# A finer timetable for chains and preparations, and one PSUM bank for the sums of two groups of heads

## What was changed

Every step of the preparations gets a place of its own in tables for batches 0 to 4 (the rest share one list); the chains have tables for batches 0, 1 and 7 and one list for the others, in which the chain now ends at 43.74 and not at 38.4. The 16 builds of the first batch's stacks, the 8 folds of the experts' weights (before: 3.6 to 7.1, one each half slot) and the stack loads are placed one by one too.

```diff
-    (-18.0, "load_x"), (-15.5, "stats_a"), (-15.0, "norm_a"), (-14.1, "ht_a"), (-13.4, "q_mm"), (-13.1, "k_mm"),
-    (-12.9, "split_rest"), (-12.6, "split_mid"), (-12.5, "split_low"), (-12.2, "store_parts"), (-6.4, "v_mm"),
+    (-18.95, "load_x"), (-17.27, "stats_a"), (-16.39, "norm_a"), (-15.19, "ht_a"), (-13.78, "q_mm"), (-13.34, "k_mm"),
+    (-13.07, "split_rest"), (-12.33, "split_mid"), (-11.37, "split_low"), (-10.17, "store_parts"), (-9.12, "v_mm"),
...
+    1: [
+        (-38.8, "load_x"), (-16.05, "stats_a"), (-14.3, "norm_a"), (-13.6, "ht_a"), (-12.31, "q_mm"), (-12.3, "k_mm"),
...
-    (23.9, "heads_all"), (24.4, "attn_mm"), (24.9, "res_a"), (25.4, "stats_b"), (25.9, "norm_b"),
...
-    (37.9, "share"), (38.4, "share_t")]
+    (23.8, "heads_all"), (24.55, "attn_mm"), (25.05, "res_a"), (25.3, "stats_b"), (25.85, "norm_b"),
...
+    (38.54, "stats_d"), (40.12, "norm_d"), (41.19, "moe_t"), (42.16, "gate"), (42.81, "share"), (43.74, "share_t")]
...
+STACKS_OF = {
+    1: [
+        -9.5, -8.7, -5.61, -5.53, -5.33, -5.04, -4.52, -3.95, -3.83, -3.83, -1.61, -0.35],
...
+BUILDS_AT = [
+    -10.8, -10.2, -8.25, -7.45, -4.12, -3.18, -3.16, -3.04, 0.03, 0.73, 0.86, 1.98, 2.2, 2.67, 3.59, 3.61]
+FOLDS_AT = [1, 3.4, 3.95, 5.12, 5.69, 6.36, 9.55, 10.37]
...
-    add(3.3, "tables", 0)
+    add(-1.1, "tables", 0)
...
-            add(max(block_at(b, 0) - 1.5, first - 5.0), "share_row", b, e)
-            add(first - (1.3 if e > 0 else 0.8), "x_share", b, e)
+            add(max(block_at(b, 0) - 1.15, first - 4.65), "share_row", b, e)
+            add(first - (1.65 if e > 0 else 1.15), "x_share", b, e)
```

```diff
-            add(base + HG * g + LAG + 4.92, "head_out", b, g)
-            add(base + HG * g + LAG + 5.4, "head_t", b, g)
+        for c in range(COUPLES):
+            add(base + HG * (2 * c + 1) + LAG + 4.77, "head_out", b, c)
+            add(base + HG * (2 * c + 1) + LAG + 5.5, "head_t", b, c)
...
-                if j == 0 and (b > 0 or g > 0):
-                    pe.wait_ge(S["heads_t_s"], at(b, g, GROUPS))
+                c, sub = g // 2, g % 2
+                if j == 0 and sub == 0 and (b > 0 or g > 0):
+                    pe.wait_ge(S["heads_t_s"], at(b, c, COUPLES))
                 for r in range(HG):
-                    last = mm(ps[32 * r:32 * r + DH + 1, BANK_PV, :], v_aug[:, b % 2, j, head(g, r), :],
-                              probs[:, s % 2, r, :], start=(j == 0), stop=(j == NT - 1), tile_position=(0, 32 * r))
+                    cell = (r // 2 * COUPLES + c) * 2 + r % 2
+                    values = v_aug[:, b % 2, j, cell, SUM_ROWS * sub:SUM_ROWS * sub + 2 * SUM_ROWS]
+                    last = mm(ps[32 * r:32 * r + 2 * SUM_ROWS, BANK_PV, :], values, probs[:, s % 2, r, :],
+                              start=(sub == 0 and j == 0), stop=(sub == 1 and j == NT - 1), tile_position=(0, 32 * r))
```

More of the change, by code:

```diff
@@ L20 @@
 GROUPS = HEADS // HG
+COUPLES = GROUPS // 2
+SUM_ROWS = DH + 1
 EXPERTS, HID = 8, 512
@@ L60 @@
 PREPARE = [
-    (-18.0, "load_x"), (-15.5, "stats_a"), (-15.0, "norm_a"), (-14.1, "ht_a"), (-13.4, "q_mm"), (-13.1, "k_mm"),
-    (-12.9, "split_rest"), (-12.6, "split_mid"), (-12.5, "split_low"), (-12.2, "store_parts"), (-6.4, "v_mm"),
-    (20.0, "load_skip")]
-CHAIN = [
-    (23.9, "heads_all"), (24.4, "attn_mm"), (24.9, "res_a"), (25.4, "stats_b"), (25.9, "norm_b"),
[L66 to L70, removed]
-    (37.9, "share"), (38.4, "share_t")]
@@ new lines @@
+    (-13.07, "split_rest"), (-12.33, "split_mid"), (-11.37, "split_low"), (-10.17, "store_parts"), (-9.12, "v_mm"),
+    (20, "load_skip")]
+PREPARE_OF = {
+    0: [
+        (-18, "load_x"), (-15.5, "stats_a"), (-15, "norm_a"), (-14.1, "ht_a"), (-13.4, "q_mm"), (-13.1, "k_mm"),
+        (-12.9, "split_rest"), (-12.6, "split_mid"), (-12.5, "split_low"), (-12.55, "v_mm"), (20, "load_skip")],
+    1: [
+        (-38.8, "load_x"), (-16.05, "stats_a"), (-14.3, "norm_a"), (-13.6, "ht_a"), (-12.31, "q_mm"), (-12.3, "k_mm"),
+        (-11.87, "split_rest"), (-11.75, "split_mid"), (-10.76, "split_low"), (-10.4, "store_parts"), (-8.53, "v_mm"),
+        (20, "load_skip")],
+    2: [
+        (-22.4, "load_x"), (-20.25, "stats_a"), (-18.3, "norm_a"), (-17.35, "ht_a"), (-13.57, "q_mm"),
+        (-12.55, "k_mm"), (-10.42, "split_rest"), (-10.03, "split_mid"), (-9.9, "split_low"), (-9.41, "store_parts"),
+        (-7.43, "v_mm"), (20, "load_skip")],
+    3: [
+        (-25.5, "load_x"), (-22.66, "stats_a"), (-21.39, "norm_a"), (-20.7, "ht_a"), (-17.81, "q_mm"),
+        (-17.44, "k_mm"), (-14.41, "split_rest"), (-13.88, "split_mid"), (-11.94, "split_low"),
+        (-11.13, "store_parts"), (-5.62, "v_mm"), (20, "load_skip")],
+    4: [
+        (-27.05, "load_x"), (-21.75, "stats_a"), (-17.35, "norm_a"), (-17.11, "ht_a"), (-16.72, "q_mm"),
+        (-14.76, "k_mm"), (-14.68, "split_rest"), (-13.45, "split_mid"), (-12.82, "split_low"),
+        (-10.29, "store_parts"), (-5.86, "v_mm"), (20, "load_skip")]}
@@ new lines @@
+CHAIN = [
+    (23.8, "heads_all"), (24.55, "attn_mm"), (25.05, "res_a"), (25.3, "stats_b"), (25.85, "norm_b"),
+    (26.45, "lora_t"), (27.2, "route"), (27.65, "outer"), (27.9, "outer_t"), (28.95, "lora_mm"), (28.99, "stats_bo"),
+    (29.39, "res_b"), (29.99, "stats_c"), (32.48, "norm_c"), (33.59, "wkv_t"), (33.74, "delta"), (33.95, "mix_k"),
+    (34.76, "wkv_k"), (35.13, "mix_v"), (35.26, "wkv_v"), (35.41, "mix_r"), (35.85, "wkv_r"), (36.05, "wkv_num"),
+    (36.33, "wkv_gate"), (36.81, "wkv_mul"), (37.67, "wkv_out"), (37.71, "stats_co"), (38.41, "res_c"),
+    (38.54, "stats_d"), (40.12, "norm_d"), (41.19, "moe_t"), (42.16, "gate"), (42.81, "share"), (43.74, "share_t")]
@@ new lines @@
+CHAIN_OF = {
+    0: [
+        (23.55, "heads_all"), (24.1, "attn_mm"), (24.25, "res_a"), (24.5, "stats_b"), (25.5, "norm_b"),
+        (26.55, "lora_t"), (26.85, "route"), (27.2, "outer"), (28.2, "outer_t"), (29.35, "lora_mm"),
+        (29.6, "stats_bo"), (30.25, "res_b"), (30.8, "stats_c"), (32.05, "norm_c"), (32.45, "wkv_t"),
+        (32.55, "delta"), (33.19, "mix_k"), (33.24, "wkv_k"), (33.59, "mix_v"), (34.29, "wkv_v"), (34.79, "mix_r"),
+        (35.24, "wkv_r"), (35.54, "wkv_num"), (36.23, "wkv_gate"), (36.78, "wkv_mul"), (38.18, "wkv_out"),
+        (38.33, "stats_co"), (39.54, "res_c"), (39.99, "stats_d"), (40.88, "norm_d"), (40.94, "moe_t"),
+        (41.82, "gate"), (42.34, "share"), (44, "share_t")],
+    1: [
+        (24, "heads_all"), (24.09, "attn_mm"), (24.52, "res_a"), (25.69, "stats_b"), (26.23, "norm_b"),
+        (27.35, "lora_t"), (27.73, "route"), (27.86, "outer"), (29.09, "outer_t"), (29.48, "lora_mm"),
+        (31.15, "stats_bo"), (31.35, "res_b"), (31.42, "stats_c"), (34.32, "norm_c"), (34.98, "wkv_t"),
+        (35.05, "delta"), (35.45, "mix_k"), (35.53, "wkv_k"), (35.54, "mix_v"), (35.83, "wkv_v"), (36.42, "mix_r"),
+        (37.48, "wkv_r"), (37.49, "wkv_num"), (38.02, "wkv_gate"), (38.43, "wkv_mul"), (39.22, "wkv_out"),
+        (39.44, "stats_co"), (39.51, "res_c"), (40.49, "stats_d"), (40.77, "norm_d"), (41.48, "moe_t"),
+        (41.68, "gate"), (41.77, "share"), (42.73, "share_t")],
+    7: [
+        (24, "heads_all"), (24.85, "attn_mm"), (25.5, "res_a"), (25.9, "stats_b"), (26.75, "norm_b"),
+        (27.35, "lora_t"), (28.4, "route"), (29.1, "outer"), (29.4, "outer_t"), (30.6, "lora_mm"), (31.3, "stats_bo"),
+        (32.4, "res_b"), (32.4, "stats_c"), (33.2, "norm_c"), (34, "wkv_t"), (34.05, "delta"), (34.7, "mix_k"),
+        (34.9, "wkv_k"), (35.1, "mix_v"), (35.8, "wkv_v"), (36.8, "mix_r"), (37, "wkv_r"), (37.2, "wkv_num"),
+        (37.25, "wkv_gate"), (38.1, "wkv_mul"), (38.7, "wkv_out"), (39.15, "stats_co"), (40.05, "res_c"),
+        (40.65, "stats_d"), (41.3, "norm_d"), (42, "moe_t"), (42.85, "gate"), (43.4, "share"), (43.86, "share_t")]}
@@ L80 @@
 SUMS = [
-    (MOE_AT + 16.36, "expert_sum"), (MOE_AT + 17.1, "yt"), (MOE_AT + 17.4, "stats_do"), (MOE_AT + 17.9, "res_d")]
+    (MOE_AT + 16.36, "expert_sum"), (MOE_AT + 17.3, "yt"), (MOE_AT + 17.5, "stats_do"), (MOE_AT + 18.5, "res_d")]
 STACK_DMAS = 2 * len(SLOTS)
-STACKS_AT, STACKS_EVERY, STACKS_EVERY_FIRST = -9.9, 0.4, 0.7
+STACKS_AT, STACKS_EVERY = -9.9, 0.4
+STACKS_OF = {
+    1: [
+        -9.5, -8.7, -5.61, -5.53, -5.33, -5.04, -4.52, -3.95, -3.83, -3.83, -1.61, -0.35],
+    2: [
+        -8.2, -6.46, -6.31, -6.27, -6.07, -5.17, -4.76, -4.72, -3.06, -2.5, -2.26, -1.12],
+    3: [
+        -10.9, -10.76, -10.32, -7.05, -5.55, -4.93, -4.53, -4.47, -4.34, -3.57, -2.62, -0.48],
+    4: [
+        -9.7, -8.4, -8.15, -8.01, -6.49, -5.94, -5.23, -4.85, -3.92, -3.44, -2.72, -0.94]}
@@ L107, in make_plan @@
     add(-15.2, "select", 0)
-    add(3.3, "tables", 0)
+    add(-1.1, "tables", 0)
     for e in range(EXPERTS):
-        add(3.6 + 0.5 * e, "fold", 0, e)
-    for k, name in enumerate(("fold_gate", "b1_rows", "bias_out", "centre")):
-        add(7.8 + 0.3 * k, name, 0)
+        add(FOLDS_AT[e], "fold", 0, e)
```

(81 more changed lines are left out.)

## The computation

```python
# 1. attention, 16 heads of 8, with a bias that falls linearly with distance
scores = einsum('bhid,bhjd->bhij', q, k) / sqrt(8) - abs(i - j) * 0.5 ** h
out = softmax(scores) @ v ; f = out @ out_w.T + out_b
# 2. linear layer plus 8 rank-8 experts, weighted by a softmax router
f = x @ base_w.T + base_b + einsum('bsr,erd,bse->bsd', x @ lora_A, lora_B, gating) * 2
# 3. WKV: two recurrences along the tokens
den = den * td + exp(k_t) ; num = num * td + exp(k_t) * v_t
f = (sigmoid(r) * num / (den + 1e-8)) @ Wo.T
# 4. 8 experts of 128 -> 512 -> 128, all computed, weighted by a top-2 softmax
h = relu(x @ W1[e] + b1[e]) ; f = mean_e((h @ W2[e] + b2[e]) * mask[e])
```

## The kernel as it stood

| profiled execution | us |
|---|---|
| its own time | 1086.06 |
| its span in the trace | 1084.3 |
| PE busy, whole span | 986.8 |
| PE busy in 0 to 300 us | 230.4 |
| PE busy in 300 to 900 us | 584.9 of 600 |
| PE busy in 900 us to the end | 171.6 |
| DVE / ACT / POOL busy, whole span | 623.7 / 594.9 / 477.7 |

### Profiler output for the unedited kernel

The page is one execution under the profiler, slowest core; times in us unless marked ns, Lnnn a source line. Parts: engine busy times, 40 slices in busy tenths (PEclk is TensorE's granted clock), DMA queues, the critical chain, the costliest instruction groups (busy, mean ns, idle before and its releaser), DMA issues.

```text
span 1084.3 us, 13925 instructions
## 1 busy us (share of the span) xinstructions
PE 986.8 (91%) x4176; PEld 363.1 (33%) x4176; DVE 623.7 (58%) x2076; ACT 594.9 (55%) x1148; POOL 477.7 (44%) x871
## 2 busy tenths in 40 slices
PE   6887877668899999999999999999999999989997
PEld 2221222123233332333333433333233333444443
DVE  2568565794685657666776568566766562234100
ACT  4547655544566655765575556656465555444332
POOL 5225544642554454644564356445444544232110
PEclk8979887885999999999999999999999999999999
DMA  2312310010112110221112101201100111110110
GB/s 58 114 38 70 104 49 15 26 43 19 49 31 76 32 49 31 55 65 49 30 50 54 50 26 39 70 31 40 40 21 2 39 40 31 30 39 11 41 48 10
DMA packets 42306, 46.46 MB, mean 43 GB/s; under 512 B 7804, under 2 KB 31599, under 8 KB 40879
## 3 DMA queue, kind: packets, MB, share of 16 engines
q1 hardware_dynamic: 42230, 45.57, 15.4%
HBM read 37.40 MB, written 7.73 MB: 42 GB/s over the span
## 4 chain that ended last, share of the span: by engine, by line
PE 69%; DVE 16%; issue 4%; ACT 3%; SPq 3%; POOL 3%; DMA 2%; POOLq 0%; DVEq 0%; ACTq 0%
PE ps L795 64%; DVE biased L1120 5%; PE ps L806 2%; SPq L440 1%; DVE mixed L1197 1%; PE ps L920 1%; DVE normed_do L1087 1%; DVE x_res L1087 1%; DMA k_stack<-qk_parts_dram 1%; DVE den L1205 1%; PE ps L902 1%; DVE num L1209 1%; ACT probs L709 1%; DVE stats_do L1077 1%; DVE x_attn L1087 1%
## 5 line engine op out<-in xcount | busy, mean ns | idle before, releaser
L1120 DVE CUSTOM_DVE_ANT_0 biased<-ps,band 128x512 bf16<-128x512 f32 x512 | 329.9, 683 | 212.5 <-PE ps L795 212.2
L617 POOL TENSOR_TENSOR probs<-probs,near 128x128 f32<-128x128 f32 x512 | 244.9, 486 | 356.4 <-ACT probs L709 349.8
L709 ACT ACTIVATE probs<-ps 128x512 f32<-128x512 f32 x512 | 277.4, 596 | 49.0 <-PE ps L795 48.3
L765 ACT ACTIVATE hidden<-ps 128x512 f32<-128x512 f32 x256 | 152.6, 596 | 237.3 <-PE ps L795 237.0
L795 PE MATMUL ps<-hidden,w 128*128 128x512 f32 x512 | 280.0, 629 | 0.0
L795 PE MATMUL ps<-x_share,w 128*128 128x512 f32 x512 | 263.1, 595 | 0.3 <-POOL x_share L628 0.2
L795 PE MATMUL ps<-q_stack,k_stack 62*128 62x512 bf16 x512 | 165.2, 399 | 18.8 <-ACT probs L709 17.3
L795 PE MATMUL ps<-k_stack,q_stack 60*128 60x512 bf16 x512 | 163.8, 401 | 15.7 <-DVE maxima L1120 14.9
L795 PE MATMUL ps<-probs,v_aug 128*9 128x512 f32 x1024 | 143.4, 634 | 3.2 <-POOL probs L617 3.2
L795 PEld LDWEIGHTS ps<-hidden,w 128*128 128x128 f32 x512 | 82.3, 188 | 148.7 <-issue 100.2
L795 PEld LDWEIGHTS ps<-x_share,w 128*128 128x128 f32 x512 | 90.3, 190 | 81.9 <-issue 80.4
(11 more groups left out here) (233 smaller groups left out, 970.5 us busy)
## 6 DMA issues: line engine op xcount, KB each, us to landing
x_row<-shares SPq DMA_DIRECT2D x64, 256.0 KB, 3.5
qk_parts_dram<-qk_parts SPq DMA_DIRECT2D x84, 64.0 KB
q_stack<-qk_parts_dram SPq DMA_DIRECT2D x42, 128.0 KB
k_stack<-qk_parts_dram SPq DMA_DIRECT2D x42, 128.0 KB
w<-in_w SPq DMA_DIRECT2D x16, 256.0 KB, 4.3
x_in<-in_x SPq DMA_DIRECT2D x8, 256.0 KB, 4.7
q_stack<-max_parts SPq DMA_DIRECT2D x128, 2.0 KB
x_skip<-in_x SPq DMA_DIRECT2D x8, 256.0 KB, 3.0
```

The lines of the kernel that those rows point to most:

```text
L617: pool.tensor_tensor(block_, block_, near[:, head(g, r), :], ALU.mult).then_inc(S["near_done"], 1)
L709: act.activation(probs[:, step % 2, r, :], ps[:, BANK_EXP[v % 2], :], ACT.Exp, scale=SLOPES[head(step // NT, r)]).then_inc(S["exp_done"], 1)
L765: act.activation(hidden[:, n % 2, :], ps[:, bank_of_block(k), :], ACT.Relu).then_inc(S["hidden_s"], 1)
L1120: dve.tensor_tensor_reduce(biased[:, u % 4, :], ps[:, bank_of_max(UNITS * b + u), :], band[:, (NT - 1 - i) * P:(NT - 1 - i) * P + SEQ], 1. ...
```

## Forecast, written ahead of the run

TensorE was taken to bound the kernel from 300 us on, and before that nothing, with engines waiting for one another. The sum was 1083 - 10 - 2 - 15 - 2, about 1054 us, between 1030 and 1077.

## Measured

Run time went down by 5.2%.

After the change the kernel takes 1026.04 us (median of four runs, 1025.25 to 1028.14), against 1083.08 us for the kernel before beside it: a ratio of 0.948, 95% interval 0.946 to 0.949, or 57 us less. The profiled span fell from 1084.3 to 1024.8 us, by 59.5 us: the profiled execution of the kernel before, at 1086.06 us, was 3 us above its median, so that a stretch of its trace can be up to 3 us longer than usual.

A forecast was written before the change was run, and what follows sets the result against it.

The forecast's parts named there:

- The step that failed: Mainly first 300 us: new places win 15 us, a fifth of TensorE's 70 idle us, as it stays under-used there.
- The folds in a row: In the first 300 us: 2.09 us of products and 0.61 us of copying each, about 20 us; spreading hides the copies.
- the wait of 7.8 us for the stacks of batch 1: In the first 300 us: this wait for stack loads should shrink as well, with no separate size given.
- The shared bank: Transposes of the sums: half of 32 transposing steps go, saving about 10 us of work and 2 us of waiting.
- The steady stretch: The 600 us after the first 300, with 15 us of TensorE idle time: 2 us won from the longer chains.
- The tail: The rest of the run after the steady stretch, with 13 us of TensorE idle time: nothing won.
- The rival: Before the experts at 46: TensorE waits some 4 us for shares in each of eight batches, about 1091 us; slower: chance 0.07.

## Looking back

### Why the prediction was wrong in size

The kernel became faster, as forecast, but by 57 us and not by 29, and the 1026.0 us lie below the forecast range of 1030 to 1077.

**The main cause** is the new places of the chains of batches 0 and 1, whose steps begin at slots 24 and 40, most of them before the experts of batch 0 run beside the attention. With only these two lists put back the kernel took 1059.7 us, 33.6 of the 57 us; batch 0's list alone is worth 20.9. With all new places but the sum bank as before it took 1036.8 us, 46.1 less than before. With only the old preparations and stack loads of batches 2 to 4 put back the kernel lost 12.2 us, and with only the old sum bank 10.8; the three losses add up to 56.6 us, but they need not be additive, as the bank's 5.7 us with the old places show.

**The step that failed** is "I give the new places 15 us, a fifth of the idle time, because TensorE stays under-used there and its clock with it". The new places alone gave 46.1 us. By the traces, in which VectorE's row maxima, four to a slot, mark the slots (one execution of each kernel, that of the kernel before about 3 us slow), the stretch up to slot 48 shrank by 37.6 us; the shared bank alone gave 7.2 there and the places alone 33.4. Two things were wrong in the step.

First, the clock was taken as given, but it changed with the waits. With the old chains put back, slots 24 to 48 took 36.7 us more (the stretch ahead of them took 5.3 less): TensorE idled 20.3 us longer, and its busy time was 16.4 us longer for nearly the same products (576 against 559), at a mean clock of 0.80 and not 0.90. Of the two levels, 1.2 GHz held for about 64 us there and about 25 us after the change. The Trainium skill, "TensorE: Matmul & The Clock Gate", section "What's actually happening", describes a default that is throttled and that activity releases; the trace agrees in that the clock rose to 0.90 as idle time fell from 42.5 of 160.2 us to 22.2 of 123.5. By that rule fewer stops mean fewer slow products. A share of the idle time alone leaves out the 16.4 us.

Second, the idle time was looked for in the wrong place. The folds in a row and the wait of 7.8 us for the stacks of batch 1 were named, both before slot 24. Up to there the kernel won 3.6 us: TensorE's waits for the folds' copies, those of its weight loads included, fell from 4.3 to 1.0 us, but attention begins at 41.6 us and not at 28.6, with VectorE waiting for two loads (19.7 and 6.8 us) ahead of its first row maximum. "2.09 us of products" was also a price at the lower clock; two such products take 1.12 us later in the same trace. The statement that TensorE works 45 to 47 of 60 us and VectorE 36 to 40 before 300 us holds for the two windows named with it, but not for the one between them, where VectorE was the busier:

```profile
180.00:240.00 60.00, 43.55 (x239) 14.62 (x235) 47.08 (x145) 31.04 (x59) 33.02 (x60) 0.86 0.12 32
```

What stood in slots 24 to 48 was, in part, engines in front of a step whose input another engine was still making: with the old chains ScalarE waited 5.3, 4.6 and 3.7 us before three normalizations, exponentials behind them, against 2.3 us before one after the change. With the three normalizations of each of the two chains, and the steps right behind them, put 0.3 to 0.6 slots later in the otherwise old chains, 7.4 of the 33.6 us came back. The other 26 us are not split by a run: the three waits are all of batch 0's chain, so what makes batch 1's old list cost 12.8 us stays open, and so does the cost of TensorE's waits for VectorE in this stretch (18.9 us with the old chains, 8.6 after the change).

**The shared bank** was forecast at 12 us. It gave 5.7 us alone and 10.8 us on top of the new places. The 10 us of transposing work went as forecast (21.1 to 9.8 us), and "weigh", the product with the values, nearly kept its price with 18 columns (604 against 597 ns). But that this work lies "nearly all on an engine that sets the pace" was wrong: 40 of the 128 transposes, with 7.9 of the 21.1 us, ran in the first 300 us. And part of the saved work only became another wait: with the bank alone, TensorE's busy time between slot 48 and the last row maximum fell by 4.2 us and its idle time there grew by 1.3.

**The steady stretch** was forecast to win 2 us from longer chains. From slot 48 to the last row maximum it won 16.9 us; the new places alone gave 12.2, the bank alone 2.9. The old preparations of batches 2 to 4 cost 3.9 us there and the old chains of batches 0 and 1 0.9; the list of the later chains was not put back by itself. Of the 16.9 us 12.2 are TensorE's busy time and 4.7 its idle time. Before, its products there waited for mixes, exponentials of sublayer 3 and the divided heads (3.9, 3.1 and 2.3 us in slots 56 to 112); after, none of these is left among such waits, and the one for row maxima grew from 1.1 to 6.4 us. **The tail** was forecast at nothing and won 4.9 us, of which the bank alone gave none and the new places alone 4.2; TensorE's idle time in it, the last 10 us left aside, fell from 6.1 to 1.7 us. Batch 7's new list is the likely cause, but it was not put back by itself.

**The rival**, that chains ending at slot 43.74 leave the shares too late for the experts at 46, did not come about: the steady stretch got shorter, and ahead of the experts' first products TensorE stood idle for 2.7 us in the whole run. (In its sum, a third of the 32 us is 10.7 and not 12, which gives 1092 us.)

### What to carry to other kernels

In a kernel of engines that each work through their list in order, a step placed before its input is ready costs the engine's wait and then the wait of everyone behind it; look in the waits for an engine that waits long for a small step, and see what stood behind it. Where TensorE already stops and goes, price a removed wait with the clock: in the stretch studied here, 20 us less idle time came with 16 us less busy time for nearly the same products. Price work from the stretch in which it runs, since a product read at the lower clock looks like more work than it is (here 2.09 against 1.12 us for two products of one form).

### What the runs showed of the hardware

Doubling the weights of the value product from 9 to 18 columns, nine of them zeros, cost 8 ns in the weight load (89 to 97 ns) and about 7 ns in the median product (597 to 604 ns). These products overlap one another, so what they add to TensorE's busy time is less than that. Windows of the instructions on the tile of the values alone, first before, then after (stretch and its length; busy us and count of PE, PEld, ACT, POOL; clock; DMA share; GB/s):

```profile
500.00:600.00 100.00, 14.64 (x112) 1.66 (x112) 0.60 (x1) 0.00 (x0) 1.00 0.20 52
```

```profile
500.00:600.00 100.00, 14.75 (x112) 1.88 (x112) 0.68 (x2) 0.00 (x0) 1.00 0.16 43
```

So accumulating two groups into disjoint rows of one bank was nearly free: 0.11 us for 112 products. What the bank saves is not additive: the bank was worth 5.7 us with the old places and 10.8 us with the new.
